# Input projection stage: separate statistics banks, an accumulator in SBUF, full-row products

## The edit

The mean and the variance of a chunk are written to two PSUM banks instead of one, and each product waits for the reader of its own bank. The bank comes from acc_hi: the partial sums of the hi channels go to the SBUF tile sum_hi, which held only the final sum before, so the first tap also waits for the SiLU that read this buffer. The projection of the hi channels has 128 output columns instead of 64 (the weights twice, side by side), written to all 128 partitions, of which ScalarE reads the half it needs. The second product of x_proj has 128 input rows instead of 64: its weights lie on one half and zeros on the other. The new weight tiles are filled at the start of the stage.

```diff
@@ -1266,7 +1266,9 @@
         w_in = sb("w_in", [P, 2, 2 * C])
         cw = sb("cw", [LO, 2, 9])
         cb = sb("cb", [LO, 2])
-        w_x = sb("w_x", [LO, 2, NBC + NDT])
+        w_x = sb("w_x", [LO, NBC + NDT])
+        w_x_hi = [sb(f"w_x_hi{g}", [2 * HI, NBC + NDT]) for g in range(2)]
+        w_in_hi = sb("w_in_hi", [P, 2, 2 * HI])
         b_sa = sb("b_sa", [P, 1])
         consts = sb("consts", [P, 2])
         b_half = sb("b_half", [P, 1])
@@ -1297,10 +1299,10 @@
         u_back = [sb(f"u_back{p}", [2 * HI, ROWS, WW]) for p in range(2)]
 
         gate_ps = ps("gate_ps", [P, NPX])
+        mean_ps = ps("mean_ps", [P, NPX])
         stat_ps = ps("stat_ps", [P, NPX])
         xz_ps = [ps(f"xz_ps{t}", [LO, NPX]) for t in range(2)]
         acc_lo = ps("acc_lo", [LO, PAIR, WW])
-        acc_hi = ps("acc_hi", [2 * HI, ROWS, WW])
         xd_ps = ps("xd_ps", [LO, NPX])
 
         w_loaded = sem("w_loaded")
@@ -1312,6 +1314,7 @@
         xd_stored = [sem(f"xd_stored{p}") for p in range(2)]
         bias_ready = sem("bias_ready")
         w_folded = sem("w_folded")
+        w_in_copied = sem("w_in_copied")
         x4_summed = sem("x4_summed")
         sq_summed = sem("sq_summed")
         gate_sum = sem("gate_sum")
@@ -1345,7 +1348,8 @@
         IN_DMAS, U_DMAS = 3, 5
         VTAPS = 18
         PAIRS, LAST = CHUNKS // 2, CHUNKS // 2
-        loads = [(ln_gb, d["ln3_gb"]), (w_in, d["w_in"]), (cw, d["cw"]), (cb, d["cb"]), (w_x, d["w_x"]), (b_sa, d["b_sa"])]
+        loads = [(ln_gb, d["ln3_gb"]), (w_in, d["w_in"]), (cw, d["cw"]), (cb, d["cb"]), (w_x, d["w_x"][:, 0]), (b_sa, d["b_sa"])]
+        loads += [(w_x_hi[g][HI * g:HI * (g + 1)], d["w_x"][HI * g:HI * (g + 1), 1]) for g in range(2)]
         x2v, yv, x4v, zv = (d[k].rearrange("b (h p) n -> b p h n", h=2) for k in ("x2", "y", "x4", "sz"))
 
         LATE = 9
@@ -1366,7 +1370,7 @@
 
         @block.sync
         def _(sp):
-            for dst, src in loads:
+            for dst, src in loads[:-2]:
                 sp.dma_start(dst[:], src).then_inc(w_loaded, DMA)
 
             def load(k, waits=True):
@@ -1441,6 +1445,8 @@
                     store_parts(k.back(9))
 
             sp.wait_ge(w_ready, 1)
+            for dst, src in loads[-2:]:
+                sp.dma_start(dst[:], src).then_inc(w_loaded, DMA)
             for i in range(2):
                 load(Chunk(0, 0, i), waits=False)
             for s in range(CHUNKS + LATE + 1):
@@ -1457,6 +1463,8 @@
         def _(pool):
             nc.gpsimd.memset(mean_w[:], 1.0 / C)
             nc.gpsimd.memset(ones[:], 1.0)
+            for g in range(2):
+                nc.gpsimd.memset(w_x_hi[g][:], 0.0)
             for p in range(2):
                 nc.gpsimd.memset(taps[p][:], 0.0)
             nc.gpsimd.memset(consts[:, 0:1], LN_EPS)
@@ -1550,6 +1558,11 @@
             nc.vector.tensor_copy(bias_in[0:P, 2:4], xd_ps[0:P, 2:4])
             nc.vector.tensor_scalar(b_half[:], b_sa[:], 0.5, None, ALU.mult)
             for h in range(2):
+                for g in range(2):
+                    last = nc.vector.tensor_scalar(w_in_hi[:, h, part(g)], w_in[:, h, LO:C], ln_gb[:, h, 0:1], None, ALU.mult)
+            last.then_inc(w_in_copied, 1)
+            dve.wait_ge(w_in_copied, 1)
+            for h in range(2):
                 last = nc.vector.tensor_scalar(w_in[:, h], w_in[:, h], ln_gb[:, h, 0:1], None, ALU.mult)
             last.then_inc(w_folded, 1)
 
@@ -1557,7 +1570,7 @@
                 rows = 1 if m == LAST else PAIR
                 for i in range(lo, hi):
                     (dy, dx), high, t = TAPS[i // 2], i % 2, i // 2
-                    raw, acc, total = ((raw_lo, acc_lo, sum_lo), (raw_hi, acc_hi, sum_hi))[high]
+                    raw, acc, total = ((raw_lo, acc_lo, sum_lo), (raw_hi, sum_hi[m % 2], sum_hi))[high]
                     count = min(rows, ROWS) if high else rows
                     lanes = part(0) if high and m == LAST else slice(0, LO)
                     window = raw[m % 2][lanes, dy:dy + count, dx:dx + WW]
@@ -1567,6 +1580,8 @@
                         dve.wait_ge(raw_ready, m + 1)
                     if m or t:
                         dve.wait_ge(conv_seq, m * VTAPS + i - 1)
+                    if high and t == 0 and m >= 2:
+                        dve.wait_ge(u_ready, m - 1)
                     if t == 0:
                         ins = nc.vector.tensor_scalar(partial, window, w, None, ALU.mult)
                     elif t < 8:
@@ -1582,7 +1597,7 @@
                 dve.wait_ge(mu_ready, k.q + 1)
                 dve.wait_ge(x4_ready, k.q + 1)
                 dve.wait_ge(xg_ready, k.q)
-                mu = stat_ps[:].unsqueeze(1).broadcast_to([P, 2, NPX])
+                mu = mean_ps[:].unsqueeze(1).broadcast_to([P, 2, NPX])
                 nc.vector.tensor_tensor(xn[k.p][:], x4[k.p][:], mu, ALU.subtract).then_inc(xc_ready, 1)
 
             def normalize(k):
@@ -1775,10 +1790,10 @@
                         pe.wait_ge(x_evac, k.q * 2 - 1 + t) if k.q else None
                     else:
                         pe.wait_ge(x_evac, k.q * 2 + t - 1)
-                    lanes, at = ((slice(0, LO), slice(0, LO)), (part(k.q % 2), slice(LO, C)),
-                                 (slice(0, P), slice(2 * P, 3 * P)), (slice(0, P), slice(3 * P, 4 * P)))[t]
+                    lanes, w = ((slice(0, LO), w_in[:, :, 0:LO]), (slice(0, 2 * HI), w_in_hi[:]),
+                                (slice(0, P), w_in[:, :, 2 * P:3 * P]), (slice(0, P), w_in[:, :, 3 * P:4 * P]))[t]
                     for h in range(2):
-                        last = nc.tensor.matmul(xz_ps[t % 2][lanes], w_in[:, h, at], xg[k.p][:, h],
+                        last = nc.tensor.matmul(xz_ps[t % 2][lanes], w[:, h], xg[k.p][:, h],
                                                 start=(h == 0), stop=(h == 1))
                     last.then_inc(xz_ready, 1)
 
@@ -1791,12 +1806,13 @@
             def mean(k):
 
                 pe.wait_ge(x4_summed, k.q + 1)
+                pe.wait_ge(xc_ready, k.q)
+                nc.tensor.matmul(mean_ps[:], mean_w[:], x4_sum[:], start=True, stop=True).then_inc(mu_ready, 1)
+
+            def variance(k):
+
+                pe.wait_ge(sq_summed, k.q + 1)
                 pe.wait_ge(xg_ready, k.q)
-                nc.tensor.matmul(stat_ps[:], mean_w[:], x4_sum[:], start=True, stop=True).then_inc(mu_ready, 1)
-
-            def variance(k):
-
-                pe.wait_ge(sq_summed, k.q + 1)
                 nc.tensor.matmul(stat_ps[:], mean_w[:], sq_sum[:], start=True, stop=True).then_inc(var_ready, 1)
 
             def x_proj(k):
@@ -1805,10 +1821,10 @@
                 pe.wait_ge(u_ready, m + 1)
                 pe.wait_ge(xd_evac, k.c)
                 rows = 1 if m == LAST else ROWS
-                nc.tensor.matmul(xd_ps[0:NBC + NDT, 0:rows * WW], w_x[:, 0],
+                nc.tensor.matmul(xd_ps[0:NBC + NDT, 0:rows * WW], w_x[:],
                                  u_lo[m % 2][:, g * ROWS:g * ROWS + rows].rearrange("p r w -> p (r w)"), start=True, stop=False)
-                last = nc.tensor.matmul(xd_ps[0:NBC + NDT, 0:rows * WW], w_x[part(g), 1],
-                                        u_hi[m % 2][part(g), 0:rows].rearrange("p r w -> p (r w)"), start=False, stop=True)
+                last = nc.tensor.matmul(xd_ps[0:NBC + NDT, 0:rows * WW], w_x_hi[g][:],
+                                        u_hi[m % 2][:, 0:rows].rearrange("p r w -> p (r w)"), start=False, stop=True)
                 last.then_inc(xd_ready, 1)
 
             def step(k):
```

More of the change, by code:

```diff
@@ L1793, in mean @@
                 pe.wait_ge(x4_summed, k.q + 1)
-                pe.wait_ge(xg_ready, k.q)
-                nc.tensor.matmul(stat_ps[:], mean_w[:], x4_sum[:], start=True, stop=True).then_inc(mu_ready, 1)
+                pe.wait_ge(xc_ready, k.q)
+                nc.tensor.matmul(mean_ps[:], mean_w[:], x4_sum[:], start=True, stop=True).then_inc(mu_ready, 1)
             def variance(k):
                 pe.wait_ge(sq_summed, k.q + 1)
+                pe.wait_ge(xg_ready, k.q)
                 nc.tensor.matmul(stat_ps[:], mean_w[:], sq_sum[:], start=True, stop=True).then_inc(var_ready, 1)
```

## The computation

```python
gate = sigmoid(conv2d(y4, w_sa, b_sa, padding=1))
x4 = x3 + (y4 * gate)                      # residual, layer 1's output
mu = x.mean(1); var = ((x - mu) ** 2).mean(1)
xn = (x - mu) / sqrt(var + eps) * w + b
xz = einsum('dc,bchw->bdhw', in_proj_w, xn)        # 384 x 192
xc, z = split(xz, 2, axis=1)
xc = silu(conv3x3_depthwise(xc, conv_w) + conv_b)
x_dbl = einsum('kcd,bkdl->bkcl', x_proj_w, xs)     # 4 directions, 20 rows each
...                                                # scans, output norm, output projection
```

## Baseline

| what | value |
|---|---|
| time, median of 3 runs (lowest to highest) | 3084.76 us (3082.04 to 3246.36) |
| the profiled execution's own time | 3089.67 us |
| its span, slowest core (core 1); all cores | 3087.9 us; 3063.2 to 3087.9 us |
| VectorE busy | 2570.5 us (83%) |
| TensorE busy | 2532.9 us (82%) |
| ScalarE busy | 2365.8 us (77%) |
| GpSimd busy | 2216.6 us (72%) |
| mean granted TensorE clock, core 1 | 0.912 |

### Its profile

How to read it: one execution, slowest core, us unless ns; L and a number is a source line. 1 busy time by engine, 2 the same in 40 slices (tenths; PEclk the granted TensorE clock), 3 DMA queues, 4 the chain that set the end, 5 groups by cost and what they waited for, 6 DMA issues and landing times. The chain is left out here.

```text
span 3087.9 us, 32182 instructions; the slowest of 8 cores (3063.2 to 3087.9 us)
## 1 busy us (share of the span) xinstructions
PE 2532.9 (82%) x7876; PEld 1137.6 (37%) x7876; DVE 2570.5 (83%) x2731; ACT 2365.8 (77%) x3304; POOL 2216.6 (72%) x1534
## 2 busy tenths in 40 slices
PE   6999998389999977998885887877788777777868
PEld 3455444235555542222211222333123444444322
DVE  5899998688888714897885999999799999999968
ACT  5999999257777745886766889888788899999833
POOL 5899998245555535776755676899669999999943
PEclk9999999589999987997867999999899988899989
DMA  3222221233434324563435550001721333332247
GB/s 106 67 77 77 77 73 51 66 102 107 120 107 120 93 66 108 160 184 115 126 102 90 89 65 27 14 15 25 203 70 48 82 88 85 90 89 63 73 126 216
DMA packets 205895, 282.84 MB, mean 92 GB/s; under 512 B 46784, under 2 KB 94848, under 8 KB 203440
## 3 DMA queue, kind: packets, MB, share of 16 engines
q1 hardware_dynamic: 205712, 280.78, 34.7%
HBM read 173.89 MB, written 106.82 MB: 91 GB/s over the span
## 5 line engine op out<-in xcount | busy, mean ns | idle before, releaser
L2245 POOL TENSOR_TENSOR d_hc<-d_h,d_hc 128x512 f32<-128x512 f32 (+2 forms) x384 | 624.8, 1630 | 143.1 <-DVE d_h L2308 108.4
L2308 DVE TENSOR_TENSOR_SCAN d_h<-d_da,d_h,d_b_ps 128x512 f32<-128x512 f32 x495 | 611.4, 1267 | 12.6 <-issue 5.8
L2521 PE MATMUL d_y_ps<-d_hc,d_ident 128*128 128x256 f32 (+1 forms) x1280 | 489.5, 508 | 72.1 <-POOL d_hc L2245 71.4
L2376 ACT ACTIVATE d_da<-d_dt,d_zero,d_a 128x512 f32<-128x512 f32 x512 | 383.8, 807 | 0.4
L302 POOL TENSOR_TENSOR a_qk<-a_qk,a_prod 128x512 f32<-128x512 f32 x264 | 336.2, 1273 | 50.5 <-ACT a_prod L533 31.2
L2290 DVE TENSOR_TENSOR d_b_ps<-d_b_ps,d_du 128x1024 f32<-128x1024 f32 (+1 forms) x272 | 312.0, 1147 | 31.3 <-POOL d_du L2220 17.7
L2521 PEld LDWEIGHTS d_y_ps<-d_hc,d_ident 128*128 128x128 f32 x1280 | 243.1, 204 | 226.7 <-issue 129.2
L352 DVE SCALAR_TENSOR_TENSOR a_acc_ps<-a_raw,a_wdw,a_acc_ps 128x512 f32<-128x512 f32 x462 | 309.5, 745 | 0.0
L647 PE MATMUL a_qkv_ps<-a_x,a_wqkv 96*128 96x512 f32 (+1 forms) x640 | 305.8, 602 | 0.1
L2387 ACT COPY d_hc<-d_c_ps 128x512 f32<-128x512 f32 (+2 forms) x320 | 240.0, 750 | 77.1 <-PE d_c_ps L2481 75.1
L2220 POOL TENSOR_TENSOR d_du<-d_dt,d_u 128x512 f32<-128x512 f32 x176 | 248.7, 1413 | 57.7 <-ACT d_dt L2366 36.0
(11 more groups left out here) (255 smaller groups left out, 5597.2 us busy)
## 6 DMA issues: line engine op xcount, KB each, us to landing
d_bt<-dts_turned SPq DMA_DIRECT2D x64, 512.0 KB, 5.0
a_x_in<-in_x SPq DMA_DIRECT2D x32, 384.0 KB, 3.5
x<-a_x SPq DMA_DIRECT2D x32, 384.0 KB, 3.0
v<-a_v_raw SPq DMA_DIRECT2D x32, 384.0 KB, 4.0
b_x<-x SPq DMA_DIRECT2D x32, 384.0 KB, 5.2
x<-b_x SPq DMA_DIRECT2D x32, 384.0 KB, 3.1
y<-b_y SPq DMA_DIRECT2D x32, 384.0 KB, 3.3
c_y<-y SPq DMA_DIRECT2D x32, 384.0 KB
```

Source lines behind the costliest of these rows:

```text
L2245: nc.gpsimd.tensor_tensor(c, states, c, ALU.mult).then_inc(hc_ready, 1)
L2308: nc.vector.tensor_tensor_scan(x.run(h[x.p][:, n]), x.run(da_of(x, n)), x.run(bt_of(x)[:, n - x.by_dve] if by_pool else b_ps[:, n]), initi ...
L2376: nc.scalar.activation(da_of(x, n), dt[x.n % DT_DEPTH][:], ACT.Exp, scale=a[:, x.tile, o:o + 1], bias=zero[:, 0:1]).then_inc(da_ready, 1)
L2521: last = nc.tensor.matmul(out, ident[:], hc_of(x)[:, state], start=(state == 0 and not (x.o and x.columns)), stop=(state == STATES - 1))
```

## Timing with the edit

The kernel now needs 0.64% more time.

The changed kernel takes 3105.96 us, the median of 6 runs (3100.42 to 3225.62), against 3085.14 us (3080.57 to 3246.36) for the kernel before on the same chip: the ratio is 1.0064, interval 1.0048 to 1.0080, so it is slower by some 20 us. The highest values of both kernels are runs in which cores of one die or of both had a lower granted clock; the ratio leaves them out.

What follows compares the result with a forecast made beforehand. The prediction took chunks of about 12.5 us with little slack on any engine; 58 us for upper taps in SBUF less about 13 us of saved gaps gave 45 us more: 3130 us, range 3070 to 3185.

Steps and rivals of the forecast that it cites:

- What the SBUF accumulator does: Changed stage: a VectorE tap reading two SBUF inputs and a GpSimd instruction each wait until the other's instruction ends.
- the step that failed: Upper taps on VectorE: 0.7 us lost per tap, four taps per chunk, 2.8 us.
- What the slack hides: VectorE, per chunk: slack takes one of the 2.8 us lost, leaving 1.8 us.
- the term that was forecast at 58 us: Upper accumulator in SBUF: 1.8 us more per chunk over 32 chunks, 58 us.
- The padding: TensorE: no stream time, short gaps at shape changes removed, perhaps 5 to 15 us; about 13 us in the sum.
- the way to the other side: Second half: padding and fewer gaps hold the clock at full and GpSimd absorbs the contention; ends at 3045 us.
- The banks: Separate mean and variance banks remove little: the mean product stands behind the projections in TensorE's queue anyway.
- The clock in the first half: First half of the stage: a less busy TensorE may also lose granted clock; no separate size given.

## Looking back

### Why the prediction was right in direction and wrong in size

The main cause of the measured slowdown is the upper accumulator in SBUF, that is, the partial sums of the 64 hi channels. Its taps (one step of the 3x3 convolution on VectorE) read two SBUF tensors and wait for GpSimd's instructions, which read SBUF: the 144 upper taps take 178.6 us instead of 107.2. With this part alone the kernel took 3116.34 us, ratio 1.0094, 29 us more than before. The padding of the two products to 128 columns and 128 rows, which alone takes 36 us off (3049.45 us, ratio 0.9884), gives back some 11 of the 29 beside it, and the separate banks for mean and variance nothing: together 20 us more (ratio 1.0064).

- *What the SBUF accumulator does.* The prediction said that a tap with two SBUF inputs and a GpSimd instruction wait for each other's end, read from two other VectorE operations and a GpSimd sum in the last stage. Right, and shown: upper taps that started with no GpSimd instruction in flight, or in its last 0.1 us, took 0.73 us, the others 1.51, and both kinds 0.74 with the accumulator in PSUM. GpSimd waits too: its sum of two halves of x4 went from 1267 to 1559 ns. The Trainium skill (SBUF — State Buffer, "Who interferes with whom") calls the port pair that VectorE and GpSimd share "an exclusive lock" and says that the order of issue decides who blocks. The trace agrees with the lock: a tap that met a GpSimd instruction ended 0.74 us, its bare time, after a point 0.19 us ahead of the recorded end of that instruction. The order can't be read off: where both started within 0.04 us, once the tap waited (2.86 us) and once GpSimd did (2.98 us for 2.35).
- *What it costs: the step that failed.* The prediction took 0.7 us lost per upper tap, four taps per chunk, 2.8 us. The taps lost 71.4 us over 144, which is 0.50 us each and 2.2 us per chunk. The 0.7 rested on GpSimd being busy over three quarters of the time. In the changed kernel that share is right (39.92 and 39.35 of 50 us in two windows), but only 94 of the 144 taps, 65%, met one of its instructions, and these lost some 0.77 us each. The prediction counted 128 taps; the first tap of each pair of chunks, with one SBUF input and its output in SBUF, lost nearly as much (742 to 1196 ns).
- *What the slack hides.* The prediction let slack take 1.0 us of a chunk. With the SBUF sums alone VectorE's waits fell by 38.7 us, 1.2 us a chunk. So the term that was forecast at 58 us (90 of taps less 32 of slack) measured 29 by the time and 31 by the trace: 69.5 us of taps less 38.7 us of waits. Of what it was too high, 20 us are the taps and 7 the slack.
- *The padding.* The prediction gave it 13 us, from gaps where the shape changes. Beside the SBUF accumulator it gave some 11 us, so the sum wasn't spoiled here, but alone it gives 36. That 13 and 11 nearly agree is luck: up to the 18th of the 32 chunks the changed kernel and the one without its padding are level (240.8 and 241.3 us from the first scaling on VectorE), and the padding's gain (427.6 against 441.4 us at the last) comes behind that, where the granted clock was 0.82 to 0.87 with it and 0.77 to 0.79 without. The gap is real: from the start of x_proj's second product to the projections 1.01 us became 0.86, and the projections 3.85 became 3.60 us. The Trainium skill (TensorEngine Tiling (Array Packing), "Key Properties") says that a change of the tiling mode drains TensorE. The shorter steps agree; that a drain is what filled them isn't shown. What the sum left out is that the granted clock in the second half of the stage (from about 1384 us, behind the last gate products) rises, from 0.70 to 0.78 before to 0.86 to 0.90 with the padding alone, and that VectorE waits there for the chain mean, variance, scaling: of 34 us gained by the padding alone (by the traces) 7 came up to the 18th chunk and 27 after it. The prediction had put the clock down as the way to the other side, worth 3045 us. The padding alone comes near that, but the whole change doesn't: the prediction's other condition, that GpSimd absorbs the contention, didn't come true.
- *Why the two don't add.* Both draw on the same waits of VectorE, 99.4 us before. The padding alone removes 35.7 of them, the longer taps alone fill 38.7, and both together only 55.5. Where VectorE is busy 49.64 of 50 us, as from 1380 to 1430 us, a faster TensorE can't help any further. Seen from the padded kernel, the SBUF accumulator costs 54 us (ratio 1.0060 against 0.9884).
- *The banks.* Separate banks for mean and variance were forecast to do little: right. One bank in place of two changes the ratio from 1.0064 to 1.0060 (intervals 1.0048 to 1.0080 and 1.0020 to 1.0099).
- *The clock in the first half.* The prediction said that a less busy TensorE may lose clock there. The clock fell, from 1.00 to 0.92, as TensorE went from 47.65 to 44.71 us busy of 50, but the lower busy time alone doesn't explain it: with the SBUF sums alone TensorE was busy only 89.2 to 90.1 of 104 us (1280 to 1384 us) and the clock stayed at 1.00 on all cores. In that stretch VectorE was busy all 104.00 us, in the changed kernel 100.0 to 101.6. With the second bank or the padding beside the SBUF sums the clock was 0.90 to 0.97 there. What brings it down, and what it costs, stays open.

The size was therefore wrong by the SBUF term, 58 us forecast and 29 measured, and the sum was 45 us forecast against 20 measured.

What stays open: whether the clock of the second half rises because of the missing gaps or because the products are wider. Both come with the padding, and no run parts them. The padding of x_proj alone wasn't run either; with the projection's alone (3061.75 us, ratio 0.9916) the kernel took 26 us less.

### What to carry to other kernels

Before an accumulator moves from PSUM to SBUF to free a bank, count the inputs that VectorE then reads from SBUF, and look at how busy GpSimd is beside it: here each tap lost 0.50 us on average, two thirds of its own length. When one engine's waits are the slack, two changes that use it up don't add, so try each alone: this change carried a part that is worth 36 us alone, and one that costs 29 us alone and 54 beside it. Equal shapes for neighbouring matmuls can be worth it even when half of the product is thrown away: here 64 columns took 737 ns on average and 128 columns 766.

### What the runs showed of the hardware that was not expected

- A run of taps that read SBUF twice shuts GpSimd out for as long as it lasts. With lower and upper sums in SBUF, one GpSimd sum of 1.26 us took 6.13 us beside five taps, and the kernel 169 us more: some 122 us of longer taps and 39 us of longer waits on VectorE. In the changed kernel a lower tap that accumulates in PSUM stands between two upper ones, and there GpSimd gets its turn.
- The first tap, a product by a scalar with one SBUF input, ran 128 x 1024 elements in 740 ns when its output was in SBUF, against 1274 ns into PSUM. It also waits for GpSimd: the upper first tap took 742 ns into PSUM, and into SBUF 470 ns with no GpSimd instruction beside it but 1196 on average. The Trainium skill (SBUF — State Buffer, "Who interferes with whom") counts this operation among those that may use both ports and so contend; both numbers agree.
- TensorE's granted clock in the second half was higher with the padding (0.87) while its busy time was lower: 154.91 us of 216, against some 185 us before. Part of that is the clock itself, as products followed each other every 0.43 us at the higher level and every 0.85 at the lower; the records were 296 against 269 to 289.
